# Linear attention with a mixture of experts: order lists for the first steps and the last part, an early table load, another order in the middle

### What does this kernel compute?

```python
x = x + attn(layernorm(x))            # causal linear attention, 16 heads of 16
x = x + moe(layernorm(x))
# attn: q, k = elu(x @ Wq.T) + 1, elu(x @ Wk.T) + 1; v = x @ Wv.T
#       out_i = q_i @ sum_{j<=i}(k_j v_j) / (q_i . sum_{j<=i} k_j + 1e-8); out @ Wo.T
# moe:  scores = sigmoid(x @ gate_w.T); the best 2 of 4 groups, then the best 4 of 8 experts
#       out = sum_e weight_e * (silu(x @ Wg_e) * (x @ Wu_e)) @ Wd_e + the shared expert
```

### What was edited?

Entries are now written as name.index.block or name.index.lag. The first two steps (t = 0 and 1) and the last part (from t = 16 on) have lists of their own, with every block written out; steps 2 to 15 run a middle list, whose order is new on all five engines, and so is the table of banks. In the first part GpSimd makes rstd1 of block 0 ahead of its pieces, ScalarE applies it behind piece 0, and block 1's normalisation and first products stand before block 0's attention ends. On the queue, x of block 1 and the first three pieces are issued ahead of the constants, bias and router weights. ScalarE runs a small Tanh ahead of its wait for the constants. VectorE waits for them only behind the first statistics.

```diff
+BEGIN, END = 2, B
+STEP = {
+    "PE": """
+        up.5.3 k.1.1 q.0.1 up.3.3 q.1.1 down.0.3 gate.4.3 wo.1.2 k_turn.0.1 up.4.3 wo.0.2 down.1.3 k_turn.1.1
...
+FIRST = {
+    "PE": """
+        turn.1.0 turn.0.0 k.0.0 k.1.0 q.0.0 v.1.0 k_turn.1.0 q.1.0 k_turn.0.0 v.0.0 den_turn.0.0 den_turn.1.0
+        scores.0.0 spread.0.0 state.0.0 scores.1.0 spread.1.0 values.0.0 turn.1.1 inter.0.0 scores.2.0
+        inter.1.0 turn.0.1 values.1.0 state.1.0 scores.3.0 values.2.0 k.0.1 inter.2.0 inter.3.0 values.3.0
+        """,
+    "ACT": """
+        piece.0.0 ln1_apply.0.0 piece.1.0 turn.1.0 piece.2.0 turn.0.0 piece.3.0 k.0.0 piece.4.0 k.1.0 q.0.0
...
+    "POOL": """
+        rstd1.0.0 piece.2.0 piece.3.0 piece.4.0 qk.0.0 qk.1.0 piece.5.0 piece.6.0 rstd1.0.1 piece.7.0 qk.0.1
+        qk.1.1 piece.8.0 piece.9.0 piece.10.0 rstd2.0.0
+        """,
+    "DVE": """
+        ln1_stats.0.0 ln1_stats.0.1 piece.0.0 turn.1.0 piece.1.0 turn.0.0 k.0.0 cum.0.0 k.1.0 q.0.0 cum.1.0
...
+    "SP": """
+        load_x.0.0 piece.0.0 load_x.0.1 piece.1.0 piece.2.0 consts.0.0 piece.3.0 piece.6.0 piece.4.0 piece.5.0
+        piece.9.0 piece.7.0 piece.8.0
+        """,
+}
+LAST = {
...
-def program(order):
-
-    last = max(lag for _, _, lag in order)
-    return [(name, i, t - lag) for t in range(B + last) for name, i, lag in order if 0 <= t - lag < B]
+def entries(text):
+
+    return [(name, int(i), int(n)) for name, i, n in (entry.split(".") for entry in text.split())]
+
+
+def program(engine):
+
+    step = entries(STEP[engine])
+    middle = [(name, i, t - lag) for t in range(BEGIN, END) for name, i, lag in step if 0 <= t - lag < B]
+    return entries(FIRST[engine]) + middle + entries(LAST[engine])
...
+            act.wait_ge(zeros_set, 1)
+            nc.scalar.activation(warm[:, :], v_win[:, 0, 0, 1, :], ACT.Tanh)
             act.wait_ge(small_in, 48)
...
-            dve.wait_ge(small_in, 48)
...
                     layernorm_stats(x_in[b % XB], veps1)
+                    if b == 0:
+                        dve.wait_ge(small_in, 48)
```

More of the change, by code:

```diff
@@ L25 @@
 BANKS = 6
[L29 to L74, removed]
-BANK = {
[L76 to L84, removed]
@@ new lines @@
+BEGIN, END = 2, B
+STEP = {
+    "PE": """
+        up.5.3 k.1.1 q.0.1 up.3.3 q.1.1 down.0.3 gate.4.3 wo.1.2 k_turn.0.1 up.4.3 wo.0.2 down.1.3 k_turn.1.1
+        gate.5.3 den_turn.0.1 gate.6.3 v.1.1 down.2.3 v.0.1 down.3.3 den_turn.1.1 up.6.3 gate.7.3 scores.0.1
+        gate.8.3 up.8.3 state.0.1 up.7.3 down.4.3 scores.1.1 values.0.1 down.5.3 spread.1.1 turn.3.2 down.6.3
+        inter.0.1 spread.0.1 turn.2.2 down.7.3 inter.1.1 scores.2.1 values.1.1 router.0.2 gate.0.2 scores.3.1
+        gate.1.2 turn.1.0 up.1.2 gate.2.2 turn.0.0 state.1.1 up.0.2 down.8.3 up.2.2 gate.3.2 values.2.1
+        values.3.1 weights_turn.0.2 k.0.0 inter.2.1 inter.3.1
+        """,
+    "ACT": """
+        gate.7.3 gate.8.3 split.7.3 split.6.3 turn.3.2 spread.1.1 spread.0.1 turn.2.2 ln1_apply.0.0 route.0.2
+        turn.1.0 gate.0.2 split.8.3 at.0.1 turn.0.0 gate.1.2 split.0.2 gate.2.2 weights_turn.0.2 gate.3.2
+        k.0.0 q.0.0 k.1.0 split.1.2 at.1.1 q_split.0.0 q.1.0 q_split.1.0 split.3.2 gate.4.2 split.2.2
+        k_turn.0.0 gate.5.2 gate.6.2 v.0.0 k_turn.1.0 wide.0.0 split.5.2 split.4.2 v.1.0 wide.1.0
+        """,
+    "POOL": """
+        split.6.3 split.7.3 rstd1.0.0 weigh.8.3 split.8.3 split.0.2 weigh.1.2 split.1.2 weigh.3.2 weigh.2.2
+        qk.0.0 split.3.2 split.2.2 weigh.4.2 qk.1.0 weigh.5.2 split.4.2 rstd2.0.1 split.5.2 weigh.6.2
+        weigh.7.2
+        """,
+    "DVE": """
+        ln2_apply.0.2 up.8.3 mask.7.1 mask.5.1 mask.6.1 mask.4.1 turn.3.2 ln1_stats.0.0 turn.2.2 mask.8.1
+        mult.0.1 mask.10.1 mask.11.1 router.0.2 mask.9.1 route.0.2 mask.12.1 mask.14.1 mask.13.1 mask.15.1
+        turn.1.0 gate.0.2 rank0.0.2 turn.0.0 gate.1.2 up.0.2 up.1.2 gate.2.2 rank1.0.2 state.1.1 up.2.2
+        gate.3.2 mult.1.1 result.0.3 k.0.0 at.0.1 cum.0.0 q.0.0 k.1.0 up.3.2 at.1.1 q.1.0 cum.1.0 gate.4.2
+        wo.0.1 wo.1.1 up.4.2 gate.5.2 ln2_stats.0.1 up.5.2 den_turn.0.0 gate.6.2 den_turn.1.0 up.6.2 gate.7.2
+        mask.0.0 mask.3.0 mask.1.0 mask.2.0 state.0.0 gate.8.2 up.7.2
+        """,
+    "SP": """
+        load_x.0.0 cw_store.0.2 cw_load.0.2 store.0.3 cw_load.1.2 cw_load.2.2 cw_load.3.2 cw_load.4.2
+        cw_load.7.2 cw_load.6.2 cw_load.5.2
+        """,
+}
@@ new lines @@
+FIRST = {
[3 more added lines that the diff above has]
+        inter.1.0 turn.0.1 values.1.0 state.1.0 scores.3.0 values.2.0 k.0.1 inter.2.0 inter.3.0 values.3.0
+        """,
+    "ACT": """
+        piece.0.0 ln1_apply.0.0 piece.1.0 turn.1.0 piece.2.0 turn.0.0 piece.3.0 k.0.0 piece.4.0 k.1.0 q.0.0
+        v.1.0 piece.5.0 q.1.0 v.0.0 piece.6.0 q_split.0.0 k_turn.0.0 k_turn.1.0 wide.0.0 q_split.1.0 wide.1.0
+        spread.0.0 ln1_apply.0.1 spread.1.0 turn.1.1 turn.0.1 at.0.0 piece.7.0 k.0.1 at.1.0 k.1.1 q.0.1
+        piece.8.0 q.1.1 k_turn.1.1 q_split.1.1 k_turn.0.1 v.1.1 q_split.0.1 v.0.1 piece.9.0 piece.10.0
+        wide.1.1 wide.0.1
+        """,
+    "POOL": """
+        rstd1.0.0 piece.2.0 piece.3.0 piece.4.0 qk.0.0 qk.1.0 piece.5.0 piece.6.0 rstd1.0.1 piece.7.0 qk.0.1
+        qk.1.1 piece.8.0 piece.9.0 piece.10.0 rstd2.0.0
+        """,
+    "DVE": """
+        ln1_stats.0.0 ln1_stats.0.1 piece.0.0 turn.1.0 piece.1.0 turn.0.0 k.0.0 cum.0.0 k.1.0 q.0.0 cum.1.0
+        q.1.0 den_turn.0.0 den_turn.1.0 mask.0.0 mask.2.0 mask.3.0 state.0.0 mask.1.0 mask.4.0 mask.6.0
+        mask.7.0 mask.5.0 turn.1.1 mask.8.0 mask.11.0 mask.9.0 mask.10.0 turn.0.1 mult.0.0 state.1.0 mask.14.0
+        mask.12.0 mask.13.0 mask.15.0 at.0.0 k.0.1 mult.1.0 cum.0.1 at.1.0 k.1.1 q.0.1 cum.1.1 q.1.1 wo.1.0
+        wo.0.0 den_turn.0.1 ln2_stats.0.0 den_turn.1.1 mask.2.1 mask.0.1 mask.1.1 mask.3.1 state.0.1
+        """,
+    "SP": """
+        load_x.0.0 piece.0.0 load_x.0.1 piece.1.0 piece.2.0 consts.0.0 piece.3.0 piece.6.0 piece.4.0 piece.5.0
+        piece.9.0 piece.7.0 piece.8.0
+        """,
+}
@@ new lines @@
+LAST = {
+    "PE": """
+        q.0.15 k.1.15 q.1.15 down.0.13 k_turn.0.15 up.3.13 up.5.13 wo.0.14 gate.4.13 wo.1.14 down.1.13 up.4.13
+        gate.5.13 gate.6.13 down.2.13 den_turn.0.15 v.0.15 k_turn.1.15 up.6.13 den_turn.1.15 v.1.15 gate.7.13
+        scores.0.15 gate.8.13 state.0.15 up.8.13 up.7.13 scores.1.15 values.0.15 inter.0.15 down.3.13
+        down.4.13 turn.2.14 spread.1.15 spread.0.15 turn.3.14 down.5.13 values.1.15 scores.2.15 inter.1.15
+        router.0.14 gate.0.14 down.6.13 down.7.13 scores.3.15 gate.1.14 up.1.14 up.0.14 state.1.15 down.8.13
+        up.2.14 values.2.15 values.3.15 weights_turn.0.14 gate.3.14 inter.2.15 inter.3.15 up.3.14 up.4.14
+        gate.2.14 gate.6.14 down.0.14 wo.1.15 wo.0.15 gate.4.14 up.7.14 gate.5.14 up.6.14 down.1.14 up.5.14
+        down.2.14 turn.2.15 turn.3.15 down.3.14 gate.8.14 up.8.14 router.0.15 gate.7.14 gate.2.15 up.1.15
+        down.4.14 up.2.15 gate.0.15 down.5.14 weights_turn.0.15 gate.1.15 down.6.14 up.0.15 down.7.14
+        down.8.14 gate.3.15 up.3.15 up.4.15 gate.4.15 gate.5.15 down.0.15 up.5.15 down.1.15 gate.6.15
+        gate.8.15 down.2.15 up.6.15 gate.7.15 up.8.15 up.7.15 down.3.15 down.4.15 down.5.15 down.6.15
+        down.7.15 down.8.15
+        """,
+    "ACT": """
+        gate.7.13 gate.8.13 split.6.13 split.7.13 turn.2.14 spread.1.15 spread.0.15 turn.3.14 split.8.13
+        route.0.14 gate.0.14 gate.1.14 at.0.15 split.0.14 weights_turn.0.14 gate.3.14 gate.2.14 at.1.15
+        split.1.14 split.3.14 gate.6.14 split.2.14 gate.4.14 gate.5.14 turn.3.15 turn.2.15 split.5.14
+        split.4.14 split.6.14 gate.8.14 route.0.15 gate.7.14 split.8.14 split.7.14 weights_turn.0.15 gate.1.15
+        gate.0.15 split.0.15 gate.2.15 split.1.15 gate.3.15 split.2.15 gate.5.15 gate.4.15 split.3.15
+        split.4.15 split.5.15 gate.6.15 gate.8.15 gate.7.15 split.6.15 split.7.15 split.8.15
+        """,
+    "POOL": """
+        weigh.8.13 split.7.13 split.8.13 split.6.13 split.0.14 weigh.3.14 weigh.1.14 weigh.2.14 split.3.14
+        split.2.14 split.1.14 rstd2.0.15 weigh.5.14 split.5.14 weigh.4.14 weigh.6.14 split.4.14 split.6.14
+        weigh.8.14 weigh.7.14 split.8.14 split.7.14 split.0.15 weigh.1.15 weigh.2.15 weigh.3.15 split.2.15
+        split.1.15 split.3.15 weigh.4.15 weigh.5.15 split.5.15 split.4.15 weigh.6.15 weigh.8.15 weigh.7.15
+        split.6.15 split.7.15 split.8.15
+        """,
+    "DVE": """
+        mask.4.15 ln2_apply.0.14 up.8.13 mask.7.15 mask.5.15 mask.6.15 turn.2.14 turn.3.14 mask.9.15
+        mask.11.15 mask.8.15 mask.10.15 router.0.14 mult.0.15 gate.0.14 route.0.14 mask.14.15 mask.15.15
+        mask.12.15 rank0.0.14 gate.1.14 mask.13.15 rank1.0.14 up.1.14 up.0.14 result.0.13 state.1.15 at.0.15
+        mult.1.15 gate.3.14 up.3.14 gate.2.14 at.1.15 up.2.14 gate.6.14 wo.0.15 wo.1.15 ln2_stats.0.15 up.6.14
+        ln2_apply.0.15 gate.4.14 gate.5.14 up.4.14 up.5.14 turn.2.15 turn.3.15 router.0.15 gate.8.14 up.8.14
```

(133 more changed lines are left out.)

### Where does the old version spend its time?

One profiled execution on the slowest core, in us unless ns is written; L12 is line 12 of the kernel. 1 busy time (PEld: TensorE's weight loads), 2 busy tenths in 40 slices (PEclk: granted clock), 3 DMA queues, 4 the chain that ended last, 5 costly groups with the idle time before them and its releaser, 6 DMA issues.

```text
span 1129.0 us, 23113 instructions
## 1 busy us (share of the span) xinstructions
PE 1080.8 (96%) x8944; PEld 937.1 (83%) x8944; DVE 817.4 (72%) x1762; ACT 447.7 (40%) x812; POOL 444.7 (39%) x366
## 2 busy tenths in 40 slices
PE   1779999999999999999999999999999999999998
PEld 1667888888888888888888888888888888888887
DVE  2878787768767777777777777777776777777652
ACT  3544334443443435333453433444344343432232
POOL 4310533524244352524434243352434434243545
PEclk9898999999999999999999999999999999999999
DMA  5000201112020121201112120111202012110311
GB/s 209 1 20 7 89 2 58 57 48 66 8 88 20 48 67 39 75 1 58 57 48 66 34 78 4 51 64 49 66 2 87 27 48 66 37 59 1 94 48 66
DMA packets 38075, 56.92 MB, mean 50 GB/s; under 512 B 3280, under 2 KB 20432, under 8 KB 37968
## 3 DMA queue, kind: packets, MB, share of 16 engines
q1 hardware_dynamic: 37968, 55.45, 15.6%
HBM read 46.78 MB, written 8.65 MB: 49 GB/s over the span
## 4 chain that ended last, share of the span: by engine, by line
PE 91%; DVE 4%; DMA 1%; ACT 1%; issue 1%; POOL 1%; SPq 0%; DVEq 0%; POOLq 0%; ACTq 0%
PE bank L727 49%; PE y_bank L727 18%; PE bank L825 6%; PE bank L839 6%; PE bank L772 2%; PE bank L853 2%; PE bank L812 2%; PE bank L876 1%; PE bank L865 1%; PE bank L879 1%; PE bank L860 1%; DVE scores L618 1%; PE bank L805 1%; DMA out_y<-x_mid 1%; DMA cw_all<-in_w_qkvo 1%
## 5 line engine op out<-in xcount | busy, mean ns | idle before, releaser
L517 POOL TENSOR_TENSOR et<-et,cw_all 128x512 f32<-128x512 f32 x128 | 164.4, 1290 | 258.0 <-DVE et L713 248.5
L521 POOL TENSOR_TENSOR h_lo<-et,h_hi 128x512 fp32r<-128x512 f32 x144 | 188.9, 1317 | 119.0 <-ACT h_hi L481 117.5
L727 PE MATMUL bank<-xt_hi,wg_hi 128*128 128x512 f32 x576 | 234.5, 407 | 0.8 <-DVE scores L618 0.8
L727 PE MATMUL bank<-xt_hi,wg_lo 128*128 128x512 f32 x576 | 226.7, 394 | 0.0
L727 PE MATMUL bank<-xt_lo,wg_hi 128*128 128x512 f32 x576 | 225.7, 392 | 0.0
L472 ACT ACTIVATE et<-bank 128x512 f32<-128x512 f32 x144 | 85.3, 592 | 259.7 <-POOL h_lo L521 197.6
L618 DVE TENSOR_TENSOR scores<-bank,cst 128x512 f32<-128x512 f32 x256 | 165.4, 684 | 29.5 <-PE bank L825 28.4
L727 PE MATMUL y_bank<-wd_hi,h_hi 128*128 128x256 f32 x576 | 168.6, 293 | 0.0
L727 PE MATMUL y_bank<-wd_lo,h_hi 128*128 128x256 f32 x576 | 162.5, 282 | 0.0
L727 PE MATMUL y_bank<-wd_hi,h_lo 128*128 128x256 f32 x576 | 161.9, 281 | 0.0
L707 DVE SCALAR_TENSOR_TENSOR et<-et,bank 128x512 f32<-128x512 f32 x144 | 97.8, 680 | 87.1 <-ACT et L472 87.0
(11 more groups left out here) (119 smaller groups left out, 1973.1 us busy)
## 6 DMA issues: line engine op xcount, KB each, us to landing
cw_all<-cw_dram SPq DMA_DIRECT2D x128, 256.0 KB, 3.8
x_in<-in_x SPq DMA_DIRECT2D x16, 512.0 KB, 3.9
out_y<-x_mid SPq DMA_DIRECT2D x16, 512.0 KB, 3.4
scores<-in_w_gate_up SPq DMA_DIRECT2D x4, 512.0 KB, 8.9
cw_all<-in_w_qkvo SPq DMA_DIRECT2D x2, 512.0 KB, 6.5
x_mid<-in_w_down SPq DMA_DIRECT2D x1, 512.0 KB, 10.4
cw_all<-in_w_down SPq DMA_DIRECT2D x1, 512.0 KB, 5.9
x_mid<-in_w_gate_up SPq DMA_DIRECT2D x1, 256.0 KB, 9.7
```

What stands on the lines that cost most here:

```text
L517: nc.gpsimd.tensor_tensor(et[:, i % ET, :], et[:, i % ET, :], cw_all[:, (i - 1) % CW, :], ALU.mult)\
L521: nc.gpsimd.tensor_tensor(h_lo[:, i % HR, :], et[:, i % ET, :], h_hi[:, i % HR, :].bitcast(f32), ALU.subtract).then_inc(h_lo_done, 1)
L727: ins = nc.tensor.matmul(dst, l, r, start=first and n == 0, stop=last and n == 2, skip_group_check=shared)
```

### How long did it take before?

| what | us |
|---|---|
| median of 3 runs (1126.47 to 1132.13) | 1129.57 |
| the profiled execution's own time | 1130.74 |
| its span | 1129.0 |
| TensorE busy | 1080.8 (96%) |
| VectorE busy | 817.4 (72%) |
| ScalarE / GpSimd busy | 447.7 / 444.7 |
| TensorE's first matmul starts | 21.67 |
| block 0's variance is ready on VectorE (start 8.30 plus 0.17) | 8.47 |
| last matmul ends, then result and store to the end of the span | 1124.2 |
| chain of waits, shares | TensorE 91%, VectorE 4%, DMA 1%, ScalarE 1%, issue 1%, GpSimd 1% |

### Faster or slower?

The kernel now needs 1.6% less time.

The changed kernel takes 1111.60 us, the median of 4 runs (1110.14 to 1112.73), against 1129.19 us before in 4 runs: 17.6 us less, a ratio of 0.9843 with a 95% interval of 0.9815 to 0.9871. Against the median of all 31 runs of the kernel before (1128.03) it is 16.4 us less.

What follows compares the result with a forecast made beforehand. The prediction took TensorE to bound the kernel, with the winnable time in the first 100 us. From 1129.6 us it took 6 for the start, 8 for the first steps and at most 1 for the middle: 1115 us, range 1103 to 1130.

Steps and rivals of the forecast that it cites:

- The first matmul: Start: with rstd first and constants at an estimated 12 us, first matmul near 15.5 us instead of 21.67, gain about 6 us.
- The first steps: From 25 to 105 us: roughly 22 us of idle time and lost clock, of which lists of their own recover 8 us.
- The middle: Middle steps: a new order can win at most about 0.4 us a step, some 5 us in all; 1 us counted.
- The last part: End: no idle TensorE before its last matmul; result and store, 4.8 us, stay.
- The risk that the prediction named: Middle: new order and banks leave 1.5 us waits in 14 steps, 21 us, giving 1137 us; chance of slower 0.09.
- The table load: Start: the load of 1.28 us at 8.85 falls into the transfers, as part of the first matmul estimate.

### Why was the prediction right in its sum and wrong in two of its terms?

The prediction was 1115 us, 1103 to 1130, faster; measured were 1111.60 us, 17.6 us less than before.

**The main cause.** TensorE, which bounds the kernel, idles less. In the two profiled executions its idle time is 9.4 us less in the first 130 us, 6.1 us less between 130 and 1000 us and 1.0 us more behind that, 14.5 us in all (48.2 to 33.7); another 4.3 us are busy time, which goes with the clock. The new middle order pays only with lists of their own for the two ends. Alone, run with holes at both ends, it took 1141.4 us, 12.6 us more than the kernel before beside it (1128.75). With the list of the last part added and the start still with holes it took 1129.1, with the first list added and the end still with holes 1125.6, and with both 1111.6. The old middle order with lists of its own at both ends was not run, so how much of the gain that would bring stays open; with block 0's rstd and its normalisation moved forward and nothing else, the kernel before already took 6.3 us less (1121.72 against 1128.03).

**The first matmul, right.** The prediction put it near 15.5 us for 21.67, with the constants at 12 us, late because 2.5 MB go ahead of them, and a gain of 6 us. It came at 15.70, with the release by the small transfers at 11.75. Block 0's rstd no longer waits behind two pieces of weights on GpSimd. The 12 us were met in part by luck: the estimate counted a dip to about 100 GB/s for the small transfers, and the rate never fell below 306 GB/s from 3 to 12 us; an estimate from the byte rates is that 3.4 MB had moved by 11.75 us, more than the 2.5 MB and the 0.25 MB of the small transfers. In the kernel before, where the constants are issued early, the same move of rstd alone brought the first matmul to 13.19 us and block 0's first product to 19.68; the changed kernel has that product at 20.73, the kernel before at 25.07. So nothing at the start speaks for the new order of the queue, which was not run by itself. Of the 6.3 us that this move brought some 2 us are clock, an estimate from the mean clocks of all runs (0.9962 against 0.9942).

**The first steps, near in size, half of it on unsteady ground.** 8 us were to come back from waits and slow clock. Behind the first matmul, idle time fell by 3.4 us (9.4 - 6.0). The mean clock of the first 130 us rose from 0.93 to 0.96 in the two profiled executions, and TensorE's busy time fell by 4.3 us, but over all runs the mean clock of the whole kernel is 0.9942 before and 0.9945 after, so that part can't be counted on. Against the new middle order with holes the first list gives both: without it TensorE idles for 11.2 us more in the first 130 us, and all 10 runs have a lower clock (0.986 to 0.989).

**The middle, mis-sized.** The prediction allowed 0.4 us a step, called that some 5 us in all, and then counted 1. The trace shows 6.1 us, all of it: TensorE is busy for 869.90 of 870 us, where it was for 863.79. The failing step was to treat a small idle time that comes back in every step as an unknown rest. In the kernel before, 5.0 of the 6.2 us were one wait of 0.39 us in each of 13 steps, for a PSUM bank that VectorE drained one entry too late; the profile labels it issue. With two neighbours of VectorE's list exchanged that wait was gone and the step was 66.7 us instead of 67.0; the time of that kernel did not fall measurably (ratio 0.9991, 0.9968 to 1.0013).

**The last part, right as a difference, wrong as a reading.** The prediction said that the last part had no idle TensorE to win. As a difference to the kernel before that held, at 1.0 us more idle. But the list is needed: without it the changed kernel takes 14.0 us more, since TensorE waits 7.1 us for the low halves that GpSimd makes and 2.7 us for one that VectorE makes. The risk that the prediction named, a wait in each middle step, was looked for in the wrong place. The middle got no wait at all; without their lists the ends would have got some 11 and 10 us more idle time (39.0 against 27.8 us up to 130 us, 15.9 against 5.8 behind 1000 us).

**The sum, in part by luck.** Forecast were 6 + 8 + 1 = 15 us. The two profiled executions give 6.0 for the first matmul, 3.4 for the waits behind it, 6.1 for the middle, less 1.0 at the end, and 4.3 of busy time: 18.8 us, and 17.6 by the medians. The middle was put 5 us too low, and the waits of the first steps bring less than half of their 8 us; the rest of those hangs on the clock.

**The table load, wrong.** The prediction counted its 1.28 us into the 6 us of the start. In the changed kernel it is on no path: with the early Tanh taken out the load ran from 6.50 to 7.78 us, nearly 4 us before the small transfers let ScalarE go (11.53), and the first matmul came at 15.47 us. By the Trainium skill, "ScalarE: Activation LUTs", section "What ACT_TABLE_LOAD costs", a load takes about 1283 ns; the trace agrees with 1.28 us.

### What carries over to other kernels?

In a software pipeline of fixed lists, the order that is tight when all lags are present need not be the one that fills and empties it well: here the tighter middle, run with holes, cost 10 to 12 us more idle time at each end than lists of their own. That holds for this middle order: the old one, run with holes, idled for 15.5 us behind the first matmul and for 4.8 us behind 1000 us. Judge the three parts by windows of their own, and price each alone. A gap of the same length at the same place in every step may be a dependency, whatever the label; here it was one. Look up which buffer the next instruction takes, and who frees it last.
